# Graph network with two residual layers: table rows of 1024 B instead of 1280 B, and the mean of x taken out by a second TensorE product

## The edit

A row of the table no longer holds x minus its mean. It holds the two late sums, the early sum and x, in that order: four fields of 64 instead of five. In SBUF the rows keep their old distance (PLACE); the fifth field takes the sum of the three sums, which VectorE now makes in one reduction instead of two additions. The residual adds x itself, and TensorE adds minus the mean of x to the product with W2: a product of the turned x (64 rows) with a 64x64 matrix of -1/64, accumulated in the same place of PSUM. The operations that made the mean and the centred x are gone. The turned rows are in three buffers instead of two, HELD is 36 instead of 40, and the sync queue's gate on the node loads waits for the scatters' own semaphore instead of GpSimd's count.

```diff
-HELD = 40
+HELD = 36
-    ROW = 5 * F
+    ROW, PLACE = 4 * F, 5 * F
...
-            act.wait_ge(S["x_mean"], k + 1)
-                for j in range(J):
-                    last = nc.scalar.activation(x_b[h][0:n, 3 * j * F:(3 * j + 1) * F],
-                                                x_b[h][0:n, (3 * j + 1) * F:(3 * j + 2) * F], ACT.Identity,
-                                                bias=mean_x[h][0:n, j:j + 1])
...
                 if gated:
-                    sp.wait_ge(chain[2]["landed"], at(i, off + 2 - LAG)[0])
+                    sp.wait_ge(chain[2]["scatter"], 16 * G * at(i, off + 2 - LAG)[0])
...
-                    sp.dma_start(nin[(off - AHEAD) % 4][0:rows(k), :], nodes_of(table, k)).then_inc(
+                    sp.dma_start(v3(nin[(off - AHEAD) % 4][0:rows(k), :], PLACE)[:, :, 0:ROW],
+                                 v3(nodes_of(table, k), ROW)).then_inc(
                         node_in[(off - AHEAD) % 4], 16)
...
-                        xg[off % 4][0:n, g * ROW:(g + 1) * ROW], None, table[:, :],
+                        xg[off % 4][0:n, g * PLACE:g * PLACE + ROW], None, table[:, :],
...
-                reuse(act, S["hid"], u - 1)
-                nc.scalar.copy(xaT[v][:, 0:count * n], t_ps[q // 2][:, 0:count * n]).then_inc(S["turn_sb"], 1)
+                step = at(i, off)[0]
+                if in_step(step - 1, q):
+                    act.wait_ge(S["y"], quad_of(step - 1, q) + 1)
+                nc.scalar.copy(xaT[q][:, 0:count * n], t_ps[q // 2][:, 0:count * n]).then_inc(S["turn_sb"], 1)
...
                 for c in range(count):
-                    last = nc.tensor.matmul(y_ps[v][0:n, c * F:(c + 1) * F], hT[q][:, c * n:(c + 1) * n], w2c[:, :],
-                                            start=True, stop=True)
+
+                    nc.tensor.matmul(y_ps[v][0:n, c * F:(c + 1) * F], hT[q][:, c * n:(c + 1) * n], w2c[:, :],
+                                     start=True, stop=False)
+                    last = nc.tensor.matmul(y_ps[v][0:n, c * F:(c + 1) * F], xaT[q][0:F, c * n:(c + 1) * n],
+                                            less_mean[:, :], start=False, stop=True)
...
-                dve.wait_ge(S["x_made"], k + 1)
-                nc.vector.tensor_reduce(total_x[h][0:n, :], row[:, :, F:2 * F], AX_X, ALU.add).then_inc(S["x_tot"], 1)
-                dve.wait_ge(S["x_tot"], k + 1)
-                reuse(dve, S["x_dev"], k - 1)
-                nc.vector.tensor_scalar(out=mean_x[h][0:n, :], in0=total_x[h][0:n, :], scalar1=-1.0 / F, scalar2=None,
-                                        op0=ALU.mult).then_inc(S["x_mean"], 1)
...
-                nc.vector.tensor_tensor(v[:, :, 3 * F:4 * F], v[:, :, 3 * F:4 * F], v[:, :, 4 * F:5 * F],
-                                        ALU.add).then_inc(S[pre + "summed"], 1)
-                dve.wait_ge(S[pre + "summed"], k + 1)
-                nc.vector.tensor_tensor(v[:, :, 2 * F:3 * F], v[:, :, 2 * F:3 * F], v[:, :, 3 * F:4 * F],
+
+                nc.vector.tensor_reduce(v[:, :, 4 * F:5 * F],
+                                        v[:, :, 0:3 * F].rearrange("p j (s f) -> p j f s", f=F), AX_X,
                                         ALU.add).then_inc(S[pre + "added"], 1)
...
-                                        v3(tile[0:n, 0:c * ROW], ROW)[:, :, 0:F], ALU.add).then_inc(S["res"], 1)
+                                        v3(tile[0:n, 0:c * PLACE], PLACE)[:, :, 3 * F:4 * F], ALU.add).then_inc(S["res"], 1)
```

More of the change, by code:

```diff
@@ L115, in x_place @@
         if is_tail(k):
-            return table[P * COLS:N, :].rearrange("(p j) w -> p j w", p=REST)[:, :, 0:3 * F]
-        return table[0:P * COLS, :].rearrange("(p j) w -> p j w", p=P)[:, bass.ds(k * J, J), 0:3 * F]
+            return table[P * COLS:N, :].rearrange("(p j) w -> p j w", p=REST)[:, :, 2 * F:4 * F]
+        return table[0:P * COLS, :].rearrange("(p j) w -> p j w", p=P)[:, bass.ds(k * J, J), 2 * F:4 * F]
     def last_size(f):
@@ L166, in build @@
         eps = sb("eps", [P, 1])
+        less_mean = sb("less_mean", [F, F])
         idx_i = [sb("src_i", [P, TL + 1], I32), sb("dst_i", [P, TL + 1], I32)]
@@ L183, in build @@
         gidx = slots_of(sb, "gidx", [P, G], I32, slots=4)
-        edge_rows = sb("edge_rows", [P, 4 * G * ROW])
-        node_rows = sb("node_rows", [P, 4 * J * ROW])
+        edge_rows = sb("edge_rows", [P, 4 * G * PLACE])
+        node_rows = sb("node_rows", [P, 4 * J * PLACE])
         node_out = sb("node_out", [P, 4 * JF])
@@ L196, in build @@
         assert ZW + 4 * (TL + 1) + G * P <= HELD * JF - 7 * G * F
-        xg, nin = views(edge_rows, 4, G * ROW), views(node_rows, 4, J * ROW)
+        xg, nin = views(edge_rows, 4, G * PLACE), views(node_rows, 4, J * PLACE)
         x1n = views(node_out, 4, JF)
@@ L200, in build @@
         early_in = [v3(t, JF) for t in views(node_rows, 4, 2 * JF)[2:4]]
[L201 to L204, removed]
+        x_b = [node_rows[:, 8 * JF + h * 2 * JF:8 * JF + (h + 1) * 2 * JF] for h in range(2)]
+        xaT = slots_of(sb, "xaT", [2 * F, 4 * P], slots=3)
         hT = slots_of(sb, "hT", [HID, 4 * P], slots=3)
@@ L240, in build @@
             "zero_made early_s_zeroed early_d_zeroed sums_zeroed spare_zeroed b2_spread acc_zeroed consts w_loaded w_zero w_turned idx_loaded filled ident_made mask_made "
-            "spare_made table_step tables_made eps_made fold_ps weights_made w2_tot x_made early_added x_tot x_mean x_dev "
+            "spare_made table_step tables_made eps_made fold_ps weights_made w2_tot x_made early_added "
             "attr_high attr_left attr_mid attr_split msg_high msg_left msg_mid msg_split "
-            "e_summed n_summed e_added n_added turned turn_sb hid hid_sb y res "
+            "e_added n_added turned turn_sb hid hid_sb y res "
             "e_sq e_sqsum e_std e_rstd e_x1 "
@@ L315, in clear_sums @@
                 n = RP // ZEROED
-                place = table.rearrange("(p r) w -> p r w", p=P)[:, bass.ds(piece * n, n), 3 * F:5 * F]
+                place = table.rearrange("(p r) w -> p r w", p=P)[:, bass.ds(piece * n, n), 0:2 * F]
                 sp.dma_start(place, zeros[:, 0:2 * F].unsqueeze(1).to_broadcast([P, n, 2 * F])).then_inc(
@@ L359, in store_x @@
                 k = 2 * n + h
-                sp.wait_ge(S["x_dev"], k + 1)
-                sp.dma_start(x_place(k), v3(x_b[h][0:rows(k), :], 3 * F)).then_inc(x_stored[h], 16)
+                sp.wait_ge(S["x_made"], k + 1)
+                sp.wait_ge(S["early_added"], k + 1)
+                sp.dma_start(x_place(k), v3(x_b[h][0:rows(k), :], 2 * F)).then_inc(x_stored[h], 16)
             def store_same(i, off):
@@ L404, in _ @@
                 sp.wait_ge(chain[1]["scatter"], 16 * G * (n + 1))
-            sp.dma_start(table[N:NT, :].rearrange("(p r) w -> p r w", p=32)[:, :, 0:3 * F],
-                         zeros[0:32, 0:3 * F].unsqueeze(1).to_broadcast([32, (NT - N) // 32, 3 * F])).then_inc(
+            sp.dma_start(table[N:NT, :].rearrange("(p r) w -> p r w", p=32)[:, :, 2 * F:4 * F],
+                         zeros[0:32, 0:2 * F].unsqueeze(1).to_broadcast([32, (NT - N) // 32, 2 * F])).then_inc(
                 S["spare_zeroed"], 16)
@@ L616, in copy_pay, with sums_step @@
                 nc.scalar.copy(pay[c][off % 4][:, 0:w], sum_ps[c][s][:, 0:w]).then_inc(chain[c]["pay"], 1)
-            def sums_step(i, off, stream=False):
+            def sums_step(i, off):
                 for c in (0, 1):
@@ L624, in sums_step @@
                         copy_pay(c, i, off - 1)
[L625 to L634, removed]
-                act.wait_ge(S["x_mean"], k + 1)
-                for j in range(J):
-                    last = nc.scalar.activation(x_b[h][0:n, 3 * j * F:(3 * j + 1) * F],
-                                                x_b[h][0:n, (3 * j + 1) * F:(3 * j + 2) * F], ACT.Identity,
-                                                bias=mean_x[h][0:n, j:j + 1])
-                last.then_inc(S["x_dev"], 1)
             act.wait_ge(S["tables_made"], 1)
@@ L644, in _ @@
                 sums_step(0, n)
-            with act.Fori(1, FROM // 4) as i:
+            with act.Fori(1, SB // 4) as i:
                 for n in range(4):
                     sums_step(i, n)
[L648 to L652, removed]
             for k in range(SB // 4 * 4, SB + 2):
-                sums_step(0, k, stream=True)
+                sums_step(0, k)
             def stage_gidx(i, off):
@@ L853, in turn @@
                     pe.wait_ge(S["n_added"], k + 1)
-                    rows_in = nin[off % 4][:, (q - 1) * G * ROW:q * G * ROW]
+                    rows_in = nin[off % 4][:, (q - 1) * G * PLACE:q * G * PLACE]
                 if q < 2:
@@ L861, in turn @@
                     last = nc.tensor.transpose(t_ps[q // 2][:, c * n:(c + 1) * n],
-                                               rows_in[0:n, c * ROW + F:c * ROW + 3 * F], ident[0:n, 0:n])
```

(31 more changed lines are left out.)

## The program it belongs to

```python
# N = 100000 nodes, E = 50000 edges, F = 64, hidden 128, 4 heads
agg = zeros(N, 64); agg[src] += edge_attr; agg[dst] += edge_attr
x1  = layernorm(x + relu(concat([x, agg]) @ W1 + b1) @ W2 + b2)
q, k, v = per-head products of x1 with Wq, Wk, Wv
alpha   = (q[dst] * k[dst]).sum(-1) / 4 * (edge_weight * edge_weight_n2)
out     = segment_sum(alpha * v[dst], src)
return layernorm(x1 + out)
```

## The kernel as it stood

| what | value |
|---|---|
| time, median of 3 runs | 3094.88 us (3094.6 to 3104.51) |
| profiled execution, its own time | 3094.39 us |
| its span | 3092.6 us |
| PE busy in the span | 1542.6 us (50%) |
| DVE busy | 1966.4 us (64%) |
| ACT busy | 936.7 us (30%) |
| POOL busy | 2346.9 us (76%) |
| granted TensorE clock, mean | 0.696 |
| 1800 to 2300 us: PE busy, granted clock | 401.70 us of 500, 0.89 |
| 1800 to 2300 us: DVE, ACT, POOL busy | 352.22, 225.86, 396.16 us |
| DMA moved, last two of the 40 slices | 341 GB/s |

### One profiled run, no edit

One profiled execution on the slowest core, in us unless ns is written; L12 is line 12 of the kernel. 1 busy time (PEld: TensorE's weight loads), 2 busy tenths in 40 slices (PEclk: granted clock), 3 DMA queues, 4 the chain that ended last, 5 costly groups with the idle time before them and its releaser, 6 DMA issues. The chain is left out here.

```text
span 3092.6 us, 50612 instructions
## 1 busy us (share of the span) xinstructions
PE 1542.6 (50%) x14858; PEld 1228.2 (40%) x14858; DVE 1966.4 (64%) x5367; ACT 936.7 (30%) x2650; POOL 2346.9 (76%) x1623
## 2 busy tenths in 40 slices
PE   1243333333233333333248787887777877788200
PEld 1133333333222222232236565655555665566100
DVE  2254444444778878887737676676766676667766
ACT  0000000000233323332224444444444444444432
POOL 0478888888888878888867778777777777777644
PEclk8555555555555655555568888898988889889655
DMA  9869988754999999999966666666777777777699
GB/s 382 294 150 197 196 189 189 178 80 63 228 265 269 265 275 268 266 267 283 270 183 169 185 186 187 187 188 181 194 200 203 208 196 194 204 205 193 207 341 341
DMA packets 537993, 674.63 MB, mean 218 GB/s; under 512 B 193630, under 2 KB 409838, under 8 KB 525450
## 3 DMA queue, kind: packets, MB, share of 16 engines
q1 hardware_dynamic: 337468, 520.07, 51.1%
q0 software_dynamic: 187680, 102.54, 25.6%
q10 hardware_dynamic: 12802, 51.56, 4.1%
HBM read 355.24 MB, written 318.75 MB: 218 GB/s over the span
## 5 line engine op out<-in xcount | busy, mean ns | idle before, releaser
L519 POOL DMA_INDIRECT acc<-pay,targets x391 | 632.1, 1617 | 169.8 <-issue 149.0
L555 POOL DMA_INDIRECT edge_rows<-table,gidx x391 | 389.0, 995 | 126.6 <-issue 117.1
L519 POOL DMA_INDIRECT table<-pay,targets x263 | 409.6, 1558 | 85.9 <-issue 79.2
L519 POOL DMA_INDIRECT table<-held,targetd x263 | 409.1, 1555 | 81.0 <-issue 71.8
L817 PE MATMUL pair<-parts,sames 128*128 128x64 bf16 x5856 | 273.8, 216 | 323.6 <-issue 252.0
L817 PEld LDWEIGHTS pair<-parts,sames 128*128 128x128 bf16 x5856 | 253.7, 114 | 358.3 <-issue 344.2
L808 PE MATMUL pair<-ident,cols 128*128 128x128 f32 x391 | 106.1, 425 | 572.0 <-ACT cols L608 572.0
L871 PE MATMUL pair<-xaT,w 128*128 128x512 f32 x588 | 352.4, 685 | 0.7 <-ACT xaT L669 0.7
L881 PE MATMUL pair<-w2c,hT 128*128 128x64 f32 x2350 | 334.3, 292 | 1.8 <-ACT hT L677 1.7
L881 PEld LDWEIGHTS pair<-w2c,hT 128*128 128x128 f32 x2350 | 328.3, 216 | 4.1 <-ACT hT L677 2.6
L808 PEld LDWEIGHTS pair<-ident,cols 128*128 128x128 f32 x391 | 68.2, 213 | 585.9 <-ACT cols L608 454.2
(11 more groups left out here) (112 smaller groups left out, 3511.3 us busy)
## 6 DMA issues: line engine op xcount, KB each, us to landing
node_rows<-table SPq DMA_DIRECT2D x97, 1280.0 KB, 6.3
table<-node_rows SPq DMA_DIRECT2D x97, 768.0 KB
table<-held SPq DMA_DIRECT2D x24, 2112.0 KB, 9.8
same_kept<-sames SPq DMA_DIRECT2D x97, 320.0 KB, 4.9
sames<-same_kept SPq DMA_DIRECT2D x97, 320.0 KB
early_s<-held ACTq DMA_DIRECT2D x1, 25344.0 KB, 68.2
acc<-held SPq DMA_DIRECT2D x22, 1152.0 KB
node_rows<-in_x SPq DMA_DIRECT2D x97, 256.0 KB, 2.8
```

The costliest lines, as they stand in the source:

```text
L519: nc.gpsimd.indirect_dma_start(dest[:, :], bass.IndirectOffsetOnAxis(ap=target[c][off % 4][:, g:g + 1], axis=0), pay[c][off % 4][:, g * F: ...
L555: nc.gpsimd.indirect_dma_start(xg[off % 4][0:n, g * ROW:(g + 1) * ROW], None, table[:, :], bass.IndirectOffsetOnAxis(ap=gidx[off % 4][0:n, ...
```

## Forecast, written ahead of the run

GpSimd was taken to bound the joint stage at 13.3 us a step; 20 to 30 us back, less 3 us of loads and some 5 us of drain, gave about -15 us: 3080 us, range 3050 to 3150.

## On the chip

Change in run time: +18.7%.

The kernel takes 3680.4 us (median of 4 runs, 3662.66 to 3697.02) against 3099.52 us before (4 runs): a ratio of 1.1868, 95% interval 1.1839 to 1.1896. It is 581 us slower.

The account below looks back on a forecast made before the run.

Parts of the forecast that it names:

- the price of the new products: TensorE, joint stage: four more fp32 products per quad, up to 3 us a step, making about 12 to 13.9 us.
- The clock: TensorE, joint stage: with fewer stalls, the granted clock was expected to be higher than 0.89.
- The way to the other side: Joint stage: new products not hidden, TensorE 13.9 us a step, 0.6 us times 98, giving 3155 us; slower given 0.31.
- give GpSimd time back: Joint stage: reductions replacing SBUF-to-SBUF adds return 0.2 to 0.3 us a step, 20 to 30 us over 98 steps.
- The forecast's sum: Whole kernel: 20 to 30 us gained, against 3 us more loading and some 5 us in the drain; about -15 us.

## Afterwards

### Why the prediction was wrong

**The main cause.** A step has three quads, and a quad is four tiles of rows. In a quad the new product contracts over 64 rows of TensorE's array and alternates, tile by tile, with the W2 product, which contracts over 128. Each change of height costs TensorE time: alternating, two products start 0.36 us apart at the full clock; with the new product stretched to 128 rows by zeros they start 0.22 us apart, and the kernel takes 3103.5 us instead of 3680.4. Adding into the place that the W2 product has just written is not the cause: with the new product in a place of its own, still alternating, the products start 0.36 us apart too, and the kernel took 3713.6 us. The Trainium skill has the rule, in TensorEngine Tiling (Array Packing), section Tiling Modes, under Key Properties: changing the tiling mode, and not just the tile, drains TensorE. The traces agree, with about 0.14 us for each of eight changes a quad. With the four W2 products of a quad first and then its four of 64 rows, two changes a quad, the kernel took 3119.8 us.

**Where the 581 us come from**, estimated by steps. The joint stage has 98 steps. GpSimd's pace was 13.3 us a step. The alternating kernel needs 15.74 us for a step at the full clock, 98 x 2.4 = about 240 us. Over 1800 to 2800 us it took 19.2 us on average, at a granted clock of 0.80 and 0.77 in the two halves: another 98 x 3.5 = about 340 us. So less than half of the loss is the changes' own time at the full clock, and the larger part is lost while the alternating kernel runs at 1.2 GHz for part of its steps.

**The step that failed** was the price of the new products. The forecast took it from the W2 products that stood there, four tiles in 1.00 us, so at most 3 us a step, 12 to 13.9 us with the rest, and expected TensorE to stay just under GpSimd. That price holds for products of one height: stretched to 128 rows, a quad went from 0.84 to 1.73 us, 2.7 us a step. In the change as made a quad went from 0.84 to 2.81 us, 5.9 us a step, twice the most that was allowed for. The row that gave the price already named the height, 128\*128, and the diff named 64 rows for the new product; nothing was made of the difference.

**The clock** (the share of 2.4 GHz that TensorE was granted) was taken to rise from 0.89, as TensorE would wait less. For products of one height that was right: with the new product over 128 rows it was 1.00 from 1800 to 2300 us, with TensorE busy 94%. In the change as made it was 0.80 and 0.77 in the two halves of 1800 to 2800 us while TensorE's row was busy 98.6%. It fell to 1.2 GHz at about 2100 us with no wait longer than 0.38 us in the 25 us before, while with the new product over 128 rows waits of 0.64 us left it at 2.4 GHz. With the new product in a PSUM place of its own, still alternating, it was 0.77 and 0.80 as well; with the products grouped by height it was 1.00, with TensorE busy 97%. So the low clock goes with the alternation tile by tile in both kernels that have it, and with neither of the two that have as many products without it. What in the alternation brings it down was not separated.

**The way to the other side** that the forecast named, new products not hidden and 13.9 us a step, had the right engine and the right direction, but 3155 us was much too little, as it used the same price.

**What held.** GpSimd was the pace before, and replacing VectorE's additions of two SBUF operands by reductions does give GpSimd time back. With all of the change but the new product, a scatter took 1572 ns instead of 1618 and a gather 978 instead of 1000, 0.27 us a step where 0.2 to 0.3 were forecast, and that kernel took 3086.6 us, 13.8 us less than the one before. The forecast's sum was about -15 us, but that the two lie so near is in part luck. GpSimd's gaps grew, so its steps became only about 0.17 us shorter (from 1800 to 2800 us it issued 610 scatters and gathers instead of 602). From the first gather to the last scatter the profiled executions took 1313.3 us before and 1302.9 us without the new product, and what follows took 208.8 and 214.2 us.

For the scatters the trace of the kernel before shows where the time went. From 1800 to 2800 us 60 of 300 scatters took more than 1.65 us. All 60 overlapped a VectorE instruction with two SBUF inputs, 47 of them an addition of the row sums, as here:

```profile
2201.90 1.80 POOL L519 DMA_INDIRECT acc<-pay,targets  x1 [0.30 <-issue]
2202.18 0.68 DVE L1101 TENSOR_TENSOR node_rows<-node_rows 128x512 f32<-128x512 f32 x1
2202.90 0.69 DVE L1104 TENSOR_TENSOR node_rows<-node_rows 128x512 f32<-128x512 f32 x1
```

With these additions replaced and the new product left out, 1 of 306 took that long. A scatter's messages are 256 bytes a row in both kernels, so shorter rows of its own are not the reason. The gathered rows went from 1280 to 1024 bytes, and for the gathers the share of the reductions was not isolated. The Trainium skill, SBUF — State Buffer, section Who interferes with whom, says that a VectorE instruction with two SBUF inputs contends with a GpSimd instruction that reads SBUF, and that a reduction on this chip does not contend. It also tells of a probe in which tensor_tensor, the operation of these additions, did not stall DMA. The scatters agree with the first statement; they did get longer beside these additions, so of the two the measurement bears out the first.

**What the second product costs when it fits.** With 128 rows it took the medians from 3086.6 to 3103.5 us, 17 us. In the profiled executions the spans differ by 7.9 us, and the last scatter into the sums came at 2885.32 us instead of 2877.16. Both kernels issued 610 scatters and gathers from 1800 to 2800 us, so the steady pace was GpSimd's in both, and the longer steps show before and behind it. So even in the best form that was tried the second product gives back what the layout gained: 1.0014 (0.9995 to 1.0033) of the kernel before.

### What to carry to other kernels

Before taking the price of a new small matmul from one that stands beside it, compare the rows of the array that they use: fp32 products of 64 and of 128 rows in turn cost 0.36 us each here at the full clock, where products of one height cost 0.22. If heights differ, pad the shorter operand with zeros to the height of its neighbour, or group the products so that the height changes rarely. And read a TensorE row that is busy 98% with the granted clock beside it: this one was busy and ran at half the clock for part of the time.

### What the runs showed of the hardware that was not expected

The granted clock was at half for 20 us in which TensorE's row was busy 20.00 us, so a full row does not show that the clock is full. GpSimd's scatters and gathers got 46 and 22 ns shorter on average when VectorE no longer added the rows' sums from SBUF to SBUF and the gathered rows were shorter. The scatters' gain is that of the long ones: 60 of 300 took more than 1.65 us before, all beside a VectorE instruction with two SBUF inputs, and 1 of 306 afterwards.
